# The last layer of a four-layer network: gate, a convolution and the end of the image in another order

### Which function is being tuned?

```python
zxbcdt = x @ in_proj_w.T                       # z (384), x (384), B (64), C (64), dt (3)
xBC = xBC * sigmoid(depthwise 3x3 conv(xBC) + conv_b)      # silu
dts = softplus(dt + dt_bias)
# four directions k, three heads j of 128: 12 heads in all; A = -exp(A_log)
y[l] = sum over s <= l of (C[l] . B[s]) * exp(cumA[l] - cumA[s]) * dts[s] * x[s]  +  Ds * x[l]
y = sum of the four directions, each put back into image order
y = y * silu(z)
y = y * rsqrt(mean(y * y) + 1e-5) * norm_w
x = x + y @ out_proj_w.T
```

### What was edited?

Four things change. In stage 5 the blocks are projected in the order x 0, x 2, x 1, B, C; VectorE convolves x 0 ahead of the softplus; all nine taps of B become ScalarE products added by GpSimd; and the gate (projection of z and its Silu) is made there, among the blocks. The barrier between stages 6 and 7 is gone: each block of y is gated, scaled and squared after its fourth head, and square sums and output are accumulated block by block. The result is added and stored in halves and in two transfers. In stage 1 ScalarE turns a numerator that GpSimd made ahead of the sigmoids (weights) and not behind the next decay.

```diff
+ORDER3 = (0, 2, 1, 3, 4)
...
-        XJ = area(42496, 3 * T).rearrange("p (k t) -> p k t", k=3)
+        XJ = (STREAM[:, 2 * T:3 * T], STREAM[:, 3 * T:4 * T], area(38776, T))
+        Z3 = area(42496, 3 * T).rearrange("p (d t) -> p d t", d=DB)
...
-        SQ3 = area(16384, 3 * T)
-        Z3 = area(19456, 3 * T).rearrange("p (d t) -> p d t", d=DB)
+        SQ3 = CUM
+        B3 = area(23552, T)
...
-                sp.wait_ge(x_final, b * CB + CB)
-                sp.dma_start(out[bass.ds(b, 1)].rearrange("o p c t -> (o p) c t"), X[:, :, :]).then_inc(out_written, 16)
-                sp.wait_ge(out_written, b * 16 + 16)
+                for c in range(CB):
+                    sp.wait_ge(x_final, b * (2 * CB) + 2 * (c + 1))
+                    settle(sp)
+                    sp.dma_start(out[bass.ds(b, 1)][:, :, c, :].rearrange("o p t -> (o p) t"), X[:, c, :]).then_inc(out_written, 16)
...
-                add_products(XC[:, 2, :], PROD3, 4, PRODUCTS - 8, 8, pool_conv_done[2])
+                add_products(XC[:, 2, :], PROD3, 4, PRODUCTS - 16, 8, pool_conv_done[2])
+                add_products(B3, PROD3, 5, PRODUCTS - 8, 8, pool_conv_done[3])
...
                     decays(u, 1)
+                    if u and u + 1 < UNITS and u + 1 not in ON_VECTOR:
+                        turn(u + 1)
                     if u + 2 < UNITS:
                         weights(u + 2)
                     if u + 1 < UNITS:
                         decays(u + 1, 0)
-                        if u:
-                            turn(u + 1)
+                    if u + 1 in ON_VECTOR:
                         turn(u + 1)
...
-                act.wait_ge(dtv_ready, b + 1)
-                softplus([SPB[5]], None, SPB, softplus_exps3, softplus_logs3)
-                act.wait_ge(pads_clear, b * 4 + 4)
-                for i in range(5):
+                def fill(i):
                     act.wait_ge(xbc_ready, b * 5 + (i + 1))
-                    nc.scalar.activation(inner(PAD3[:, i], 3), grid(banks(BANK3[i])), ACT.Copy).then_inc(pad3_filled, 1)
-                act.wait_ge(pad3_filled, b * 5 + 5)
-                products(XC[:, 2, :], PROD3, PAD3[:, 2], CONV3[:, 2, :], range(9), 3, PRODUCTS - 8)
-                for i in range(3):
+                    nc.scalar.activation(inner(PAD3[:, ORDER3[i]], 3), grid(banks(BANK3[i])), ACT.Copy).then_inc(pad3_filled, 1)
+                def tap(block, taps):
+                    to, base = (XC[:, 2, :], PRODUCTS - 16) if block == 2 else (B3, PRODUCTS - 8)
+                    act.wait_ge(pad3_filled, b * 5 + ORDER3.index(block) + 1)
+                    for i in taps:
+                        product(to, PROD3, PAD3[:, block], CONV3[:, block, :], range(9), 3, base, i)
+                def unmix(d):
+                    act.wait_ge(z_ready[1], b * DB + (d + 1))
+                    nc.scalar.activation(Z3[:, d, :], banks(4), ACT.Silu).then_inc(z_act[1], 1)
...
+                act.wait_ge(pads_clear, b * 4 + 4)
+                fill(0)
+                fill(1)
+                tap(2, range(5))
+                act.wait_ge(dtv_ready, b + 1)
+                softplus([SPB[5]], None, SPB, softplus_exps3, softplus_logs3)
+                tap(2, (5,))
+                fill(2)
+                tap(2, (6, 7))
+                fill(3)
+                tap(2, (8,))
+                fill(4)
+                tap(3, range(4))
+                unmix(0)
+                tap(3, (4, 5))
+                input_silu(0)
+                tap(3, (6,))
+                input_silu(2)
+                tap(3, (7,))
+                input_silu(1)
+                tap(3, (8,))
+                state_silu(1)
+                unmix(1)
+                state_silu(0)
+                unmix(2)
                 stage_end(act, b, 5)
+                def gated_square(j):
+                    act.wait_ge(gated[1], b * DB + (j + 1))
+                    nc.scalar.activation(SQ3[:, j, :], YACC[:, j, :], ACT.Square).then_inc(squares[2], 1)
                 for n in range(HEADS):
                     j, k = n // ND, n % ND
...
-                stage_end(act, b, 6)
-                for i in range(DB):
-                    act.wait_ge(z_ready[1], b * DB + (i + 1))
-                    nc.scalar.activation(Z3[:, i, :], banks((4, 6, 0)[i]), ACT.Silu).then_inc(z_act[1], 1)
-                for i in range(DB):
-                    act.wait_ge(gated[1], b * (2 * DB) + (i + 1))
-                    nc.scalar.activation(SQ3[:, i * T:(i + 1) * T], YACC[:, i, :], ACT.Square).then_inc(squares[2], 1)
-                layer_std(2, R3, 6, DI, EPS5[:, 0:1])
+                    if n in (7, 11):
+                        gated_square(n // ND - 1)
+                gated_square(DB - 1)
+                nc.scalar.preload_act_table_set("natural_log")
...
+                def input_conv(i):
+                    dve.wait_ge(pad3_filled, b * 5 + (ORDER3.index(i) + 1))
+                    conv(XC[:, i, :], banks(6), PAD3[:, i], CONV3[:, i, :], 9).then_inc(conv3_done, 1)
+                    dve.wait_ge(conv3_done, b * 2 + (i + 1))
+                def cumulate(j):
+                    dve.wait_ge(row_ready, b * HD + (j + 1))
+                    v.tensor_tensor_scan(CUM[:, j, :], banks(0), SPREAD[:, j, :], 0.0, ALU.add, ALU.max).then_inc(cum_ready, 1)
+                    dve.wait_ge(cum_ready, b * HD + (j + 1))
...
+                input_conv(0)
                 dve.wait_ge(dt3_ready, b + 1)
...
                 st.done(softplus(SPB, DTS, softplus_exps3, softplus_logs3))
...
                 for j in range(HD):
...
-                for i in range(2):
-                    dve.wait_ge(pad3_filled, b * 5 + (i + 1))
-                    conv(XC[:, i, :], banks(6), PAD3[:, i], CONV3[:, i, :], 9).then_inc(conv3_done, 1)
-                    dve.wait_ge(conv3_done, b * 2 + (i + 1))
+                input_conv(1)
+                cumulate(0)
                 dve.wait_ge(pad3_filled, b * 5 + 5)
                 st.done(conv(C3, banks(6), PAD3[:, 4], CONV3[:, 4, :], len(TAPS3_DVE)))
-                for j in range(HD):
-                    if j == HD - 1:
-                        dve.wait_ge(pe_conv_done[2], b * 2 + 2)
-                        v.tensor_tensor(banks(6), banks(BANK3[4]), C3, ALU.add).then_inc(c3_ready, 1)
...
+                dve.wait_ge(pe_conv_done[2], b + 1)
+                v.tensor_tensor(banks(6), banks(BANK3[4]), C3, ALU.add).then_inc(c3_ready, 1)
+                cumulate(1)
+                cumulate(2)
                 stage_end(dve, b, 5)
...
+                def gate(j):
+                    dve.wait_ge(z_act[1], b * DB + (j + 1))
+                    dve.wait_ge(yacc_added, b * HEADS + ND * (j + 1))
+                    v.tensor_tensor(YACC[:, j, :], YACC[:, j, :], Z3[:, j, :], ALU.mult).then_inc(gated[1], 1)
+                    dve.wait_ge(gated[1], b * DB + (j + 1))
+                    v.tensor_scalar(Z3[:, j, :], YACC[:, j, :], SMALL3[:, 32 + j:33 + j], None, ALU.mult).then_inc(scaled, 1)
                 for n in range(1, HEADS):
                     scale_inputs(n)
                     dve.wait_ge(e_ready, b * HEADS + (n + 1))
                     v.tensor_tensor(EE[n % 3], EE[n % 3], GT, ALU.mult).then_inc(m_ready, 1)
                     collect(n - 1)
+                    if n % ND == 0:
+                        gate(n // ND - 1)
                 collect(HEADS - 1)
-                stage_end(dve, b, 6)
-                for i in range(DB):
-                    dve.wait_ge(z_act[1], b * DB + (i + 1))
-                    v.tensor_tensor(YACC[:, i, :], YACC[:, i, :], Z3[:, i, :], ALU.mult).then_inc(gated[1], 1)
-                for i in range(DB):
-                    dve.wait_ge(gated[1], b * (2 * DB) + (DB + i))
-                    v.tensor_scalar(Z3[:, i, :], YACC[:, i, :], SMALL3[:, 32 + i:33 + i], None, ALU.mult).then_inc(gated[1], 1)
-                dve.wait_ge(std_ready[2], b * 2 + 2)
+                gate(DB - 1)
                 for c in range(CB):
-                    dve.wait_ge(layer_out[3], b * CB + (c + 1))
-                    st.done(v.tensor_tensor(O3[:, c, :], banks(2 + 2 * c, 2, CP), R3[0:CP, :], ALU.mult))
-                    v.tensor_tensor(X[:, c, :], X[:, c, :], O3[:, c, :], ALU.add).then_inc(x_final, 1)
+                    for h in range(2):
+                        oc, xc = half(O3, h)[:, c, :], half(X, h)[:, c, :]
+                        dve.wait_ge(std_ready[2], b * 2 + (h + 1))
+                        dve.wait_ge(layer_out[3], b * (2 * CB) + (2 * c + h + 1))
+                        st.done(v.tensor_tensor(oc, PS[0:CP, 4 + 2 * c + h, :], R3[0:CP, h * HALF:(h + 1) * HALF], ALU.mult))
+                        v.tensor_tensor(xc, xc, oc, ALU.add).then_inc(x_final, 1)
                 stage_end(dve, b, STAGES)
...
+                def input_block(i):
+                    if i >= 2:
+                        pe.wait_ge(pad3_filled, b * 5 + (i - 1))
+                    in3(BANK3[i], ORDER3[i]).then_inc(xbc_ready, 1)
...
```

(136 more changed lines are left out.)

27 lines of the change are left out of this document (8 added, 19 removed).

### What did one profiled run look like?

The page is one execution under the profiler, slowest core; times in us unless marked ns, Lnnn a source line. Parts: engine busy times, 40 slices in busy tenths (PEclk is TensorE's granted clock), DMA queues, the critical chain, the costliest instruction groups (busy, mean ns, idle before and its releaser), DMA issues.

```text
span 4352.2 us, 30551 instructions
## 1 busy us (share of the span) xinstructions
PE 3681.7 (85%) x8480; PEld 1533.8 (35%) x8480; DVE 3415.6 (78%) x2244; ACT 2916.5 (67%) x2067; POOL 2732.0 (63%) x1329
## 2 busy tenths in 40 slices
PE   5898888899588888889958888888985888888898
PEld 2333333344233333334423333333442333333344
DVE  6999987286699998728669999872866999986286
ACT  6999973063699997306369999730636999973063
POOL 5999985120499998612049999851205999985120
PEclk8999999899799999989979999998997999998899
DMA  2222320000122232000022223200001222320000
GB/s 66 82 97 97 121 81 8 0 0 2 65 82 97 97 121 80 9 0 0 1 66 86 93 97 121 85 4 0 0 6 61 91 93 92 121 88 0 0 0 8
DMA packets 66722, 241.79 MB, mean 56 GB/s; under 512 B 9044, under 2 KB 9864, under 8 KB 65000
## 3 DMA queue, kind: packets, MB, share of 16 engines
q1 hardware_dynamic: 66536, 239.63, 16.8%
HBM read 229.63 MB, written 9.96 MB: 55 GB/s over the span
## 4 chain that ended last, share of the span: by engine, by line
PE 43%; DVE 22%; issue 17%; POOL 9%; ACT 6%; DMA 1%; DVEq 1%; PEldq 0%; SPq 0%; POOLq 0%; ACTq 0%; PEld 0%
PE PS L1074 42%; DVE ARENA L848 13%; POOL ARENA L446 8%; DVE ARENA L826 2%; DVE PS L765 2%; POOL ARENA L429 1%; ACT ARENA L614 1%; PE PS L1284 1%; ACT ARENA L603 1%; DMA STREAM<-in_x 1%; PEldq L316 0%; ACT L593 0%; ACT PS L593 0%; DVE ARENA L987 0%; ACT L614 0%
## 5 line engine op out<-in xcount | busy, mean ns | idle before, releaser
L1074 PE MATMUL PS<-ARENA,IDENT 128*128 128x512 f32 x3872 | 1870.8, 625 | 386.3 <-DVE ARENA L848 235.1
L446 POOL TENSOR_TENSOR ARENA<-ARENA 128x1024 f32<-128x1024 f32 x768 | 1859.9, 2457 | 67.5 <-ACT ARENA L603 51.8
L848 DVE TENSOR_TENSOR_SCAN ARENA<-PS,ARENA 128x1024 f32<-128x1024 f32 x768 | 1702.6, 2269 | 36.9 <-POOL ARENA L446 25.4
L1074 PE MATMUL PS<-ARENA 128*128 128x512 f32 (+6 forms) x3312 | 1357.9, 570 | 73.0 <-DVE ARENA L752 23.2
L1074 PEld LDWEIGHTS PS<-ARENA,IDENT 128*128 128x128 f32 x3872 | 709.2, 195 | 1545.5 <-DVE ARENA L848 650.3
L1074 PEld LDWEIGHTS PS<-ARENA 128*128 128x128 f32 (+4 forms) x3312 | 593.8, 184 | 824.6 <-issue 701.5
L614 ACT ACTIVATE ARENA<-ARENA,GCOL,A 128x2048 f32<-128x2048 f32 x384 | 783.3, 2087 | 2.4
L408 POOL TENSOR_TENSOR ARENA<-ARENA 96x1024 f32<-96x1024 f32 (+1 forms) x136 | 324.3, 2385 | 407.2 <-ACT ARENA L531 396.6
L603 ACT ACTIVATE ARENA<-ARENA 128x1024 f32<-128x1024 f32 x192 | 383.9, 2000 | 0.0
L704 ACT ACTIVATE ARENA<-ARENA,A 128x4608 f32<-128x4608 f32 x48 | 197.8, 4136 | 146.8 <-PE PS L1074 146.5
L469 POOL COPY ARENA<-ARENA 128x1024 f32<-128x1024 f32 x36 | 60.0, 1680 | 305.6 <-PE PS L1284 247.3
(11 more groups left out here) (145 smaller groups left out, 2698.7 us busy)
## 6 DMA issues: line engine op xcount, KB each, us to landing
ARENA<-bc_rows SPq DMA_DIRECT2D x288, 512.0 KB, 4.3
STREAM<-bc_rows SPq DMA_DIRECT2D x96, 512.0 KB, 3.6
STREAM<-in_x SPq DMA_DIRECT2D x8, 768.0 KB, 9.4
z_rows<-ARENA SPq DMA_DIRECT2D x12, 512.0 KB, 2.6
ARENA<-z_rows SPq DMA_DIRECT2D x12, 512.0 KB, 7.5
ARENA<-in_w SPq DMA_DIRECT2D x8, 576.0 KB, 5.3
ARENA<-in_ke SPq DMA_DIRECT2D x4, 1008.0 KB, 9.7
out_x<-STREAM SPq DMA_DIRECT2D x4, 768.0 KB, 4.3
```

The lines of the kernel that those rows point to most:

```text
L446: nc.gpsimd.tensor_tensor(slot, slot, by, ALU.mult).then_inc(drive_ready, 1)
L848: v.tensor_tensor_scan(w, a, w, 0.0, ALU.mult, ALU.add).then_inc(h_ready, 1)
L1074: return nc.tensor.matmul(to, w, x, start=start, stop=stop)
```

### How fast was the old version?

| what | before |
|---|---|
| median of 3 runs | 4356.81 us (4354.56 to 4358.51) |
| profiled execution | 4354.15 us, its span 4352.2 us |
| granted TensorE clock, mean | 0.929 |
| busy: PE, DVE, ACT, POOL | 85%, 78%, 67%, 63% of the span |
| fourth image, stage 5, 4116 to 4186 us: PE, DVE, ACT, POOL busy | 59.46, 52.33, 32.84, 19.93 us |
| fourth image, stage 6, 4186 to 4311 us | 122.57, 98.77, 66.83, 14.81 us |
| fourth image, stage 7, 4311 to 4352.2 us | 27.95, 12.29, 12.28, 0.00 us |

### Faster or slower?

| | before | after |
|---|---|---|
| median of 4 runs, same chip | 4357.66 us (4354.56 to 4359.48) | 4289.31 us (4284.59 to 4292.08) |
| span of the profiled execution | 4352.2 us | 4282.8 us |

A forecast was written before the change was run, and what follows sets the result against it. Each of three last-layer stretches had another limit, the image's end offering most; in the recurrence GpSimd and VectorE were nearly full. 4 x (14.5 + 4.5 - 2) + 10 = 78 us saved gave 4279 us, between 4240 and 4312.

The forecast's parts named there:

- The end of the image saves 14.5 us: After the last head's matmuls: 26 to 28 us instead of 41.7, about 14.5 us saved per image.
- The input stage saves 4.5 us: Last layer's input stage: 18 of 28 instructions between two scans go, first convolution starts sooner; 4.5 us saved per image.
- The heads lose 2 us: Last layer's head stage: VectorE gets two gates of 2.0 us with little room, PE may start slower; 2 us lost per image.
- The lower clock that was feared: Head stage: PE may start at a lower clock; counted within the 2 us lost per image.
- The recurrence returns 10 us: First layer's recurrence: turning numerators earlier returns at most VectorE's 25.4 us wait for GpSimd; 10 us taken in all.
- Late decays: Recurrence, counter-case: ScalarE waits for GpSimd's numerator, decays 0.6 us late in 192 units; 118 us lost, 4407 us; slower 0.04.

### Why was the prediction right, and which of its steps failed?

Forecast were 4279 us (4240 to 4312) and a gain of 78 us; measured were 4289.31 us and 68. The main cause was forecast and is shown: the gate's projections and Silus no longer stand between the last head and the end of the image. From the last head's last matmul to the end of the execution it took 41.7 us before and 24.1 after. With the gate early and the rest of the end put back as before it took 29.6 us, and the kernel 4299 us; with the gate put back behind the heads and the rest of the end kept joined it took 38.5 us, and the kernel 4349 us. The early gate carries most of the gain. Joining the end gave little without it in that last form, in which the first square sums had to wait for the late gate's last block.

That the sum came so close is in part luck: the image's end gave 5.2 us an image more than forecast, and the input stage with the start of the Gram stage 5.1 us less.

Point by point:

- *The end of the image saves 14.5 us, because the gate is already there and sums and output start block by block.* Right in mechanism, too small in size: 17.6 us in the fourth image, 19.7 in the mean of four from the heads' last multiplication. What follows the heads was taken as 26 to 28 us and took 24.1: from the last square sums to the first half block it was 2.7 us instead of 3.3, and the store ended 4.0 us after the last half block instead of 5. In the first three images 3 us more came from TensorE's clock; the forecast had read the end from the fourth image alone. Before, with TensorE idle for 2.1 and 4.0 us, the end ran at a mean granted clock of 0.87 in the third image and 0.95 in the fourth, afterwards, with no idle stretch, at 0.99 and 1.00.
- *The input stage saves 4.5 us, as 18 matmul instructions go away and the first convolution starts sooner.* This step failed: from the first projection to the first transposes it took 69.2 us, 3.4 more than before. Three things had been left out. VectorE's three spreads (multiplications of 128 x 1024 that lay dts on diagonals), 3.5 us alone, took 7.8 beside GpSimd's additions: GpSimd, idle in that stretch until then, now worked in it. The Trainium skill's "SBUF — State Buffer", section "Who interferes with whom", says that a VectorE instruction with two SBUF inputs contends with a GpSimd instruction that reads SBUF, that the shared pair of ports is an exclusive lock, and that issue order decides who blocks. The trace agrees: a spread takes 1.22 us or 3.36, and the 2.1 us between them are most of one addition of 2.4 us. And B's own path, sixteen additions in a row on GpSimd and then four Silus, had been reckoned but without its Silus' new price: read turned from SBUF two of them take 2.04 and 2.07 us, so four take 6.5 us instead of 4.5 from PSUM, and they stand behind C's. The gate's own projections and Silus had no price in this stage: with the gate put back behind the heads the first transposes came after 67.3 us, 1.9 less. VectorE's path and GpSimd's are of nearly the same length: ScalarE ended its last product for GpSimd 2.1 us before VectorE had C ready, and C's Silus stand behind both. With the spreads kept free of GpSimd, C was ready 2.9 us sooner and that product ended 2.0 us later, so the stage ended no sooner (96.2 us from the group statistics to the heads' first multiplication, 96.0 with the change); with eight of B's taps left out as well the first transposes came after 64.4 us.
- *The heads lose 2 us, to VectorE's two gates among them and perhaps a lower clock at their start.* Mis-sized in its parts: the two gates cost 3.2 us from the first to the last multiplication (85.8 to 89.0). The lower clock that was feared did the reverse in the profiled execution, which hid most of the input stage's loss: the Gram stage's first 8 transposes took 1.06 us and the next 32 matmul instructions 11.20, where they took 1.92 and 13.21 before, with TensorE idle for 2.6 us ahead of them instead of 5.1. This was not planned, and it isn't sure: in the traced execution of another version, with the same input stage but for unused diagonal weights, these 40 instructions took 15.0 us again.
- *The recurrence returns 10 us, because ScalarE turns GpSimd's numerators sooner.* About right by size, 12 us, but it is the difference of two larger numbers. With the turn alone put back, units 0 to 10 of each image lost 5.8 us and units 11 to 47 won 2.8. Early GpSimd makes every numerator and paces the scans; there the turn pays. Later VectorE makes every second numerator, and the turn ahead of the sigmoids makes the decays late: VectorE's waits for them before a scan rose to 93.5 us over the run, against 10.7 with the turn put back. Late decays were the loss that the forecast had priced at 118 us, by ScalarE waiting for GpSimd's numerator in every unit. The loss came in the later units alone, at 11 us, and not by that way: in the trace ScalarE never sat idle ahead of a turn; the turn itself, 2.0 us, now stood ahead of the sigmoids and the decay.
- *Not foreseen:* layer 2. With 13 fewer diagonal weights to make, GpSimd clears its padded tile 8.5 us sooner, and that meets VectorE's normalizing writes, which then take 6.4 instead of 1.5 us (one of four images in the profiled execution, some 4 us). With the diagonals made again the two never met and layer 2 took 57.5 us in every image, but the kernel's median was no better (4291.86 us): the executions of one version of this kernel lie up to 20 us apart, and in the execution traced there the Gram stage began at a granted clock of 0.89 instead of 1.00 on average, 3.1 us more an image. How much of the changed kernel's time such differences make is not settled, nor are the 1.5 us more between the start of an image and its first scan.

### What carries over to other kernels?

At the end of a loop body, look first for work that depends on nothing late: moving such a block (here three projections and their Silus) was worth more than streaming what remains, and the streaming gave little when its first step had to wait for the late block. Look also at the idle stretches that go with the block: here TensorE's clock no longer fell in the image's end, which gave 3 us more in three images of four. When an idle engine gets work, list what its neighbour runs in that same stretch; a pair that shares a memory path makes an operation longer that nobody touched, and making one engine's job shorter can move its next job onto such a pair. Before freeing one path of a stage, price the others: two paths within some 2 us of each other, as here, have to be shortened together.

### What did the runs show of the hardware?

- VectorE and GpSimd waited for each other's operations. Three spreads (multiplications with both inputs in SBUF) took 7.81 us beside GpSimd's additions and 3.50 without, two normalizing writes 6.37 beside a 4.92 us clearing and 1.53 without. It goes both ways: where the second write began just ahead of the clearing, the writes kept their pace and the clearing took 5.49 us. In the same section of the Trainium skill's "SBUF — State Buffer" the single-input forms of VectorE in their two-port mode are named as contending too; the clearing, which reads nothing, agrees with that.
- ScalarE read a tile in turned order (columns before rows) from SBUF at little more than half its pace (2.07 us against 1.15 for a Silu of 64 x 1024), and from PSUM at the full one (1.11 us in either order).
- The same 40 matmul instructions at the start of the Gram stage took 12.3 us at a granted clock of 1.00 and 15.0 where it was 0.88, as they began at the lower level. In the four traces in which TensorE had been idle for 1.2 to 2.7 us ahead of them they ran at 1.00 in every image; in the other four, after 4.0 to 5.5 us, at 0.87 to 0.93. The idle time alone does not set the price: after 5.5 us they took 14.1 us, after 4.0 us 13.8 in one kernel and 15.0 in another.
